# Fused two-layer transformer kernel: the fp4 rounding of the next rows in two halves, at two later places of the VectorE order

## The chip, the cores and the metric

The kernel runs on one NeuronCore of a Trainium2 chip. The metric is the device time of one execution in microseconds (us); the figure for a version is the median of several runs. Engines are named as the profile names them: PE is TensorE (matmuls), PEld its weight loads, DVE is VectorE, ACT is ScalarE, POOL is GpSimd, SP is SyncE. Each engine takes its own instructions strictly in the order in which they are written, and the engines wait for one another by semaphores.

## The reference, cut to what matters

Two layers over 4096 rows of 256 columns. The change touches only the first layer, and in it only the fp4 rounding of the normalized rows.

```python
xn = _layernorm(x, axis=-1)
x = x + _L0_attn_ref(xn, ...) + _L0_ffn_ref(xn, ...)

def fp4_quant_dequant(x):                      # blocks of 16 along the last dimension
    xb = x.reshape(shape[:-1] + (shape[-1] // BLOCK, BLOCK))
    scale = jnp.maximum(jnp.max(jnp.abs(xb), axis=-1, keepdims=True) / 6.0, 1e-12)
    idx = jnp.searchsorted(_MID, jnp.abs(xb / scale))
    q = _GRID[idx] * jnp.sign(xb / scale) * scale
def _L0_ffn_ref(x, w_gate, w_up, w_down):
    gate = fp4_linear(x, w_gate)               # x and w both rounded to fp4, 256 -> 704
    y = fp4_linear(x, w_up)
    h = jax.nn.silu(gate) * y
    return fp4_linear(h, w_down)               # h rounded to fp4 too, 704 -> 256
```

Beside it `_L0_attn_ref` computes, from the same `xn`, a linear attention (q, k, v, elu, a 256 x 256 sum), a layer norm, a gated feed-forward of width 682 and a second layer norm. The second layer (softmax attention, a light feed-forward and a routed heavy one) is not touched.

## The kernel before, in words

The program is a row of phases. `phase_kv` sums keys times values, `phase_mix` computes the rest of the first layer, `phase_project` and what follows it are the second layer. The change lies in `phase_mix` alone.

`phase_mix` works on groups of 512 rows, that is GROUP = 4 tiles of 128 rows, and there are NG = 8 groups. A group's work is cut into steps, and each engine has a list of them. PE and ACT follow the same table, `MIX_TURN`: a turn i of the loop does the rest of group i and, near its end, the first steps of group i + 1 ("ahead"). The loop runs seven turns; the last group's turn stands behind it and has no steps ahead. A head before the loop starts group 0. The steps on PE:

- `TX` (two): the four tiles of `xn` are transposed, for q. `XQ` t: tile t of the rounded rows `xq` is transposed. `Q` (two): the q projection. `F` 2t and 2t+1: the two halves of gate and up of the fp4 feed-forward for tile t.
- `N`: numerator and denominator of the linear attention. `TY`: the transposes of the normalized sum. `G` 0 to 5: gate and up of the other feed-forward, for all four tiles at once (`G` 5 has only 42 rows of weights). `HT` t: the transposes of the rounded hidden rows `hq` of tile t. `FD` t: the fp4 down projection. `D` t: the other down projection.

The end of a turn on PE reads: `F` 7, `FD` 2, `G` 4, `G` 5, `HT` 3, then `TX` 0, `TX` 1 of the next group, `FD` 3, `XQ` 0, `Q` 0, `Q` 1 (ahead), `D` 0, `F` 0 (ahead), `D` 1, `F` 1 (ahead), `XQ` 1 (ahead), `D` 2, `N` 0 (ahead), and so on. ACT copies every transpose from PSUM to SBUF and applies the activations, in the same order of steps; so its two activations for `G` 5 come before its copies for `HT` 3. A transpose step needs one of two PSUM buffers (`m_tp`), which ACT's copy of the step two places earlier frees.

DVE has an order of its own, written out by hand in `turn`:

- `norm_x`: the next group's `xn` (four instructions). `round_x`: its fp4 rounding, all four tiles in one go. That is ten instructions: `fp4_scales` (a max over blocks, and three small ones on the 64 block values) and `fp4_grid` (six over 1024 columns). It gives `xq_ready`, for which `XQ` waits.
- `gate_f(i, t, halves)`: the product `hf` of a tile's gate and up halves, after ACT has made them. `round_h(i, t)`: the fp4 rounding of `hf`, ten instructions of 704 columns; it gives `hq_ready`, for which `HT` t waits.
- `gate_g(i, n)`: the product `hT` for `G` n; all six are needed by `D` 0. `add_f(i, t)`: the residual plus the result of `FD` t, which also frees a PSUM bank (`m_out`). `q_elu`, `add_d`, `attend`, `variance`, `norm_y`: the short steps of attention and norms.

All instructions of a rounding wait for the one before (`o`, a running count), and `round_x` and `round_h` share the scratch tiles `qy` and `qm`.

Of the kernel before, what the change touches and what calls it, by code (L numbers as in the profile page):

```python
# [12 lines left out]
P = 128  # L13
C = 256
CC = C // P
GROUP = 4
N4 = GROUP * P
BLOCK = 16
# [510 lines left out]
def phase_mix(nc, T, NG):  # L529
# [4 lines left out]
    with ExitStack() as c:  # L534
# [16 lines left out]
        pair = [[c.enter_context(nc.psum_tensor(f"m_mm{k}{j}", [P, 512], F32)) for j in range(2)] for k in range(2)]  # L551
        outb = [c.enter_context(nc.psum_tensor(f"m_out{k}", [P, 512], F32)) for k in range(2)]
        names = dict(pair_ready=PAIRS, pair_free0=PAIRS // 2, pair_free1=PAIRS // 2, out_ready=OUTS, out_free0=OUTS // 2, out_free1=OUTS // 2,
                     turned=TURNS, turn_copied=TURNS, xn_ready=GROUP, xq_ready=1, qp_ready=CC, f_gated=8,
                     var_ready0=1, var_ready1=1, rstd_ready0=1, rstd_ready1=1, z_ready0=GROUP, z_ready1=GROUP, x1b_ready=GROUP, hT_ready=6, hq_ready=GROUP,
                     f_added=GROUP, y2_ready=GROUP, x_ready=GROUP)
        S = {n: Uses(sem("m_" + n), k) for n, k in names.items()}
# [8 lines left out]
        def _(pe):  # L566
# [21 lines left out]
            def step(kind, n, i):  # L588
# [7 lines left out]
                elif kind == "TY":  # L596
                    b = turn_for(i, kind, n)
                    for t in range(GROUP):
                        if n == 0:
                            pe.wait_ge(S["z_ready0"].sem, S["z_ready0"].now(i, t + 1))  # L600
                        last = pe.transpose(b[:, t, :], z[:, t, n * P:(n + 1) * P], T["ident"][:, :])
                    last.then_inc(S["turned"].sem, 1)
                elif kind == "Q":
                    b = pair_for(i, kind, n)
                    for ch in range(CC):
                        copied(i, "TX", ch)
                        last = pe.matmul(b[0][:, :], T["wqkv"][:, ch, n * P:(n + 1) * P], xT[:, ch, :], start=ch == 0, stop=ch == CC - 1)
                    last.then_inc(S["pair_ready"].sem, 1)
                elif kind == "XQ":
                    pe.wait_ge(S["xq_ready"].sem, S["xq_ready"].now(i, 1))  # L610
                    b = turn_for(i, kind, n)
                    for ch in range(CC):
                        last = pe.transpose(b[:, ch, :], xq[:, n, ch * P:(ch + 1) * P], T["ident"][:, :])
                    last.then_inc(S["turned"].sem, 1)
                elif kind == "F":
                    t, half = n // 2, n % 2
                    copied(i, "XQ", t)
                    b = pair_for(i, "F", t, half)
                    for j, wt in enumerate((T["wgq"], T["wuq"])):
                        for ch in range(CC):  # L620
                            last = pe.matmul(b[j][:, 0:HALF], xqT[:, t % 2, ch, :], wt[:, ch, half * HALF:(half + 1) * HALF],  # L621
                                             start=ch == 0, stop=ch == CC - 1)
                    last.then_inc(S["pair_ready"].sem, 1)
                elif kind == "N":
                    pe.wait_ge(S["qp_ready"].sem, S["qp_ready"].now(i, CC))
                    b = pair_for(i, kind, n)
                    for j in range(2):
                        t = 2 * n + j
                        for m in range(CC):
                            last = pe.matmul(b[j][:, 0:C + 1], qpT[:, m, t * P:(t + 1) * P],  # L630
                                             T["kv"][:, bass.ds(i // (NG // 2), 1), m, :].rearrange("p a e -> p (a e)"),
                                             start=m == 0, stop=m == CC - 1)
                    last.then_inc(S["pair_ready"].sem, 1)
                elif kind == "HT":
                    pe.wait_ge(S["hq_ready"].sem, S["hq_ready"].now(i, n + 1))
                    for part in range(2):
                        b = turn_for(i, "H", n, part)
                        for m, r0, rows in FB[4 * part:4 * part + 4]:
                            last = pe.transpose(b[0:rows, m % 4, :], hq[:, r0:r0 + rows], T["ident"][:, :])  # L639
                        last.then_inc(S["turned"].sem, 1)  # L640
                elif kind == "FD":
                    b = out_for(i, kind, n)
                    for m, r0, rows in FB:
                        copied(i, "H", n, m // 4)
                        last = pe.matmul(b[:, 0:C], hqT[0:rows, m, :], T["wdq"][0:rows, m, :], start=m == 0, stop=m == len(FB) - 1)  # L645
                    last.then_inc(S["out_ready"].sem, 1)
                elif kind == "G":
                    if n == 0:
                        copied(i, "TY", 1)
                    b = pair_for(i, kind, n)  # L650
                    _, r0, rows = GB[n]
                    for j, wt in enumerate((T["wg"], T["wu"])):
                        for ch in range(CC):
                            last = pe.matmul(b[j][0:rows, :], wt[:, ch, r0:r0 + rows], x1T[:, ch, :], start=ch == 0, stop=ch == CC - 1)  # L654
                    last.then_inc(S["pair_ready"].sem, 1)
                elif kind == "D":
                    pe.wait_ge(S["hT_ready"].sem, S["hT_ready"].now(i, 6))
                    b = out_for(i, kind, n)
                    for m, r0, rows in GB:
                        last = pe.matmul(b[:, 0:C], hT[0:rows, m, n * P:(n + 1) * P], T["wd"][0:rows, m, :], start=m == 0, stop=m == len(GB) - 1)  # L660
                    last.then_inc(S["out_ready"].sem, 1)
# [124 lines left out]
        def _(dve):  # L786
# [10 lines left out]
                                      T["rstd"][:, bass.ds(group * GROUP + t, 1)],  # L797
                                      ALU.subtract, ALU.mult).then_inc(S["xn_ready"].sem, 1)

            def round_x(i):  # L800
                dve.wait_ge(S["xn_ready"].sem, S["xn_ready"].now(i, GROUP))
                rows = xn[:, :, :].rearrange("p t c -> p (t c)")
                def before_out():
                    dve.wait_ge(S["turned"].sem, S["turned"].before(i, TURN_USE["XQ", GROUP - 1] + 1))
                fp4_scales(o, dve, rows, P, GROUP * C // BLOCK, xamax, xscale, xinv)
                fp4_grid(o, dve, rows, xq[:, :, :].rearrange("p t c -> p (t c)"), P, GROUP * C // BLOCK, xscale, xinv, qy, qm, before_out).then_inc(S["xq_ready"].sem, 1)

            def q_elu(i, m):
                _, pk, released = pair_of("Q", m)
# [53 lines left out]
            def gate_g(i, n):  # L863
                rows = GB[n][2]
                _, pk, released = pair_of("G", n)
                dve.wait_ge(S[f"pair_free{pk}"].sem, S[f"pair_free{pk}"].now(i, released + 1))
                dve.wait_ge(S["out_ready"].sem, S["out_ready"].before(i, OUT_USE["D", GROUP - 1] + 1))
                dve.tensor_tensor(hT[0:rows, n, :], tu[0:rows, n % 2, :], th[0:rows, n % 2, :], ALU.mult).then_inc(S["hT_ready"].sem, 1)
# [19 lines left out]
                dve.bn_stats(st[1][:, t, :], y2[:, t, :]).then_inc(o.sem, o.one())  # L888

            norm_x(0, 0)  # L890
            round_x(0)
            q_elu(0, 0); q_elu(0, 1)
            gate_f(0, 0, (0, 1)); round_h(0, 0)
            attend(0, 0); attend(0, 1)
# [5 lines left out]
            def turn(i, more=True):  # L900
                ahead = i + 1
                gate_f(i, 1, (0, 1))
                round_h(i, 1)
                add_f(i, 0)
                gate_f(i, 2, (0,))
                gate_g(i, 0); gate_g(i, 1)
                gate_f(i, 2, (1,))
                round_h(i, 2)
                add_f(i, 1)
                if more:  # L910
                    norm_x(ahead, ahead)
                gate_g(i, 2); gate_g(i, 3)
                gate_f(i, 3, (0,))
                if more:
                    round_x(ahead)
                gate_f(i, 3, (1,))
                round_h(i, 3)
                add_f(i, 2)
                gate_g(i, 4); gate_g(i, 5)
                add_f(i, 3)  # L920
                if more:
                    q_elu(ahead, 0); q_elu(ahead, 1)
                add_d(i, 0)
                if more:
                    gate_f(ahead, 0, (0,))
                add_d(i, 1)
                if more:
                    gate_f(ahead, 0, (1,))
                    round_h(ahead, 0)
                add_d(i, 2)  # L930
                if more:
                    attend(ahead, 0)
                add_d(i, 3)
                if more:
                    attend(ahead, 1)
                    variance(ahead, 0)
                variance(i, 1)
                if more:
                    norm_y(ahead, 0)
                norm_y(i, 1)  # L940
                dve.wait_ge(o.sem, o.n)
                dve.sem_clear(o.sem)
                o.clear()
# [1202 lines left out]
```

## Time and profile before

| | us |
|---|---|
| median of 3 runs | 2349.61 (2349.18 to 2350.59) |
| the profiled execution's own time | 2351.77 |
| its span, first to last instruction | 2350.0 |
| the stretch of `phase_mix` in it, first instruction of `norm_x` to the last `D` | 184.5 to 883.9 |

The profile is of one execution. Busy time and share of the span are given for each engine; a timeline merges consecutive instructions of the same line and shows in brackets how long the engine had been idle before them and which instruction released it. The granted clock of TensorE is given as a share of full speed: 1.00 is 2.4 GHz, 0.50 is 1.2 GHz.

### The profile page before, as it was taken

To read this page: it belongs to the slowest core of one execution; us is meant where nothing else is said; L and a number is where in the kernel's file an instruction comes from. 1 tells how busy PE (TensorE), PEld (TensorE's weight loads), DVE (VectorE), ACT (ScalarE), POOL (GpSimd) and SP (SyncE) were. 2 spreads that over 40 slices of the span, in tenths; PEclk is the share of its full clock that TensorE was granted. 3 is DMA by queue.
4 is the path that set the end of the run, shared out by engine and by line. 5 is a ranking of instruction groups with operands and counts; after the bars stand their busy time and mean duration, and the time that the engine had idled before them with its cause. 6 is when DMAs were issued, how large, how long until landed. Compare 5 with 4: busy or idle time off the path is not lost. (4 is left out here: it accounts for less than half of the span.)

```text
span 2350.0 us, 33452 instructions
## 1 busy us (share of the span) xinstructions
PE 2048.0 (87%) x10267; PEld 897.5 (38%) x10267; DVE 1018.7 (43%) x2359; ACT 1441.6 (61%) x2079; POOL 371.1 (16%) x407
## 2 busy tenths in 40 slices
PE   2886998989989994756648999999999999999998
PEld 1454555546555552434432222222222222222237
DVE  8566686686687665676751233214100000000002
ACT  2332323333233223555548999999999999999972
POOL 5111033033033034453520000000100000000000
PEclk8897999999999997778778999999999999999999
DMA  5100000000000000212121110011100010000104
GB/s 185 63 0 1 1 0 0 0 0 0 0 0 0 0 1 0 83 51 89 45 98 40 28 28 19 24 28 28 46 18 24 27 27 27 27 23 18 27 1 152
DMA packets 58921, 72.28 MB, mean 31 GB/s; under 512 B 12670, under 2 KB 50344, under 8 KB 58856
## 3 DMA queue, kind: packets, MB, share of 16 engines
q1 hardware_dynamic: 52584, 67.48, 9.3%
q10 hardware_dynamic: 5696, 2.38, 0.4%
q0 software_dynamic: 576, 1.57, 0.2%
q8 instruction: 39, 0.64, 0.1%
q14 instruction: 26, 0.21, 0.0%
HBM read 45.31 MB, written 26.08 MB: 30 GB/s over the span
## 5 line engine op out<-in xcount | busy, mean ns | idle before, releaser
L1592 ACT ACTIVATE s_e<-s_sc 128x1024 f32<-128x1024 f32 (+1 forms) x1056 | 980.2, 1003 | 53.8 <-PE s_sc L1623 46.4
L1623 PE MATMUL s_sc<-s_q,s_k 99*128 99x512 bf16 x2048 | 536.7, 383 | 26.2 <-DMA s_q<-softmax_shift 24.3
L1635 PE MATMUL s_ob<-s_e,s_v 128*32 128x512 f32 x4096 | 547.1, 606 | 0.1
L1623 PEld LDWEIGHTS s_sc<-s_q,s_k 99*128 99x128 bf16 x2048 | 158.5, 98 | 535.0 <-ACT s_e L1592 392.6
L1747 DVE COPY s_o<-s_ob 128x512 f32<-128x512 f32 x32 | 22.1, 691 | 675.1 <-PE s_ob L1635 675.1
L1635 PEld LDWEIGHTS s_ob<-s_e,s_v 128*32 128x32 f32 x4096 | 80.7, 108 | 218.3 <-ACT s_e L1592 129.8
L730 ACT ACTIVATE m_th<-m_mm,t_bg 128x512 f32<-128x512 f32 (+1 forms) x48 | 33.0, 687 | 144.0 <-PE m_mm L654 144.0
L1065 PE MATMUL p_tb<-p_identb,p_parts 128*128 128x128 bf16 x384 | 36.2, 260 | 93.1 <-POOL p_parts L1175 90.3
L720 ACT ACTIVATE m_tf<-m_mm 128x352 f32<-128x352 f32 x64 | 29.7, 463 | 129.4 <-PE m_mm L621 129.3
L1980 POOL DMA_INDIRECT x_rows<-o_routed,t_slot_row x4 | 3.9, 982 | 615.3 <-DVE o_routed L2048 615.3
L645 PE MATMUL m_out<-t_wdq,m_hqT 128*128 128x256 f32 (+1 forms) x384 | 97.3, 396 | 1.1 <-ACT m_hqT L677 1.1
L660 PE MATMUL m_out<-t_wd,m_hT 128*128 128x256 f32 (+1 forms) x384 | 94.5, 388 | 0.0
L621 PE MATMUL m_mm<-t_wgq,m_xqT 128*128 128x352 f32 x256 | 90.6, 477 | 3.9 <-DVEq L845 3.9
L654 PE MATMUL m_mm<-m_x1T,t_wg 128*128 128x512 f32 (+1 forms) x192 | 91.3, 598 | 0.0
L654 PE MATMUL m_mm<-m_x1T,t_wu 128*128 128x512 f32 (+1 forms) x192 | 90.2, 592 | 0.0
L677 ACT COPY m_hqT<-m_tp 128x512 f32<-128x512 f32 x64 | 24.3, 434 | 103.2 <-PE m_tp L639 103.2
L621 PE MATMUL m_mm<-t_wuq,m_xqT 128*128 128x352 f32 x256 | 87.2, 463 | 0.0
L645 PEld LDWEIGHTS m_out<-t_wdq,m_hqT 128*128 128x128 f32 (+1 forms) x384 | 72.4, 197 | 24.6 <-issue 12.2
L660 PEld LDWEIGHTS m_out<-t_wd,m_hT 128*128 128x128 f32 (+1 forms) x384 | 69.3, 189 | 23.8 <-issue 15.3
L820 DVE TENSOR_TENSOR m_hf<-m_tf,m_uf 128x352 f32<-128x352 f32 x64 | 44.5, 703 | 68.7 <-ACT m_uf L721 65.6
L1576 POOL DMA_INDIRECT t_gathered<-hn_rows,t_slot_row x4 | 4.1, 1034 | 440.1 <-DVE t_slot_row L1916 439.2
L1065 PEld LDWEIGHTS p_tb<-p_identb,p_parts 128*128 128x128 bf16 x384 | 30.0, 117 | 105.4 <-issue 93.5
(306 smaller groups left out, 2831.3 us busy)
## 6 DMA issues: line engine op xcount, KB each, us to landing
qk_parts<-p_partsT SPq DMA_DIRECT2D x48, 256.0 KB, 2.7
s_q<-qk_parts SPq DMA_DIRECT2D x192, 64.0 KB
s_k<-qk_parts SPq DMA_DIRECT2D x192, 64.0 KB
t_x<-in_L_attn_x SPq DMA_DIRECT2D x8, 512.0 KB, 3.8
hn_rows<-t_hn SPq DMA_DIRECT2D x8, 512.0 KB, 3.8
x_rows<-t_x SPq DMA_DIRECT2D x8, 512.0 KB, 4.6
t_v<-x_rows SPq DMA_DIRECT2D x8, 512.0 KB, 7.5
out<-t_v SPq DMA_DIRECT2D x16, 256.0 KB, 2.3
```

The source lines that it names most:

```text
L621: last = pe.matmul(b[j][:, 0:HALF], xqT[:, t % 2, ch, :], wt[:, ch, half * HALF:(half + 1) * HALF], start=ch == 0, stop=ch == CC - 1)
L645: last = pe.matmul(b[:, 0:C], hqT[0:rows, m, :], T["wdq"][0:rows, m, :], start=m == 0, stop=m == len(FB) - 1)
L654: last = pe.matmul(b[j][0:rows, :], wt[:, ch, r0:r0 + rows], x1T[:, ch, :], start=ch == 0, stop=ch == CC - 1)
L660: last = pe.matmul(b[:, 0:C], hT[0:rows, m, n * P:(n + 1) * P], T["wd"][0:rows, m, :], start=m == 0, stop=m == len(GB) - 1)
L677: return act.copy(dst, tp[n % 2][0:rows, 0:k, :])
L720: act.activation(tf[:, half, :], pair[pk][0][:, 0:HALF], ACT.Silu)
L730: act.activation(th[0:rows, n % 2, :], pair[pk][0][0:rows, :], ACT.Silu, bias=T["bg"][0:rows, n:n + 1])
L820: dve.tensor_tensor(hf[:, half * HALF:(half + 1) * HALF], tf[:, half, :], uf[:, half, :], ALU.mult).then_inc(S["f_gated"].sem, 1)
L1065: last = pe.transpose(tb[qk_][:, part, m, :], parts[:, t, part, at:at + P], identb[:, :])
L1592: act.activation(ex_of(s)[:, 0:n], sc[s % BANKS_][:, 0:n], ACT.Exp, scale=D ** -0.5).then_inc(S["exp_done"].sem, 1)
L1623: last = pe.matmul(sc[s % BANKS_][:, j * 512:(j + 1) * 512], ks[h][:, kt * P:(kt + 1) * P], qs[h][:, qc * 512:(qc + 1) * 512], start=True, ...
L1635: last = pe.matmul(ob[h][32 * qc:32 * qc + 32, :], vh[h][:, kt, :], ex_of(s)[:, j * 512:(j + 1) * 512], start=kt == 0, stop=kt == KT - 1)
```

## The change

- `round_x(i)` becomes `round_x(i, half)`: the same ten instructions over two tiles, 512 columns and 32 block values each. Half 0 does tiles 0 and 1, half 1 tiles 2 and 3. Each waits for its own tiles of `xn`, and for its own transposes of the group before.
- `xq_ready` counts two per group. On PE, `XQ` 0 and 1 wait for the first, `XQ` 2 and 3 for both.
- In DVE's turn the rounding no longer stands between the two halves of tile 3's gate. These, `round_h(i, 3)` and `add_f(i, 2)` come first, then half 0, then `gate_g` 4 and 5 and `add_f(i, 3)`, then half 1, then the two `q_elu` of the next group.
- In the head the two halves follow each other.

The diff of the parts above:

```diff
-                     turned=TURNS, turn_copied=TURNS, xn_ready=GROUP, xq_ready=1, qp_ready=CC, f_gated=8,
+                     turned=TURNS, turn_copied=TURNS, xn_ready=GROUP, xq_ready=2, qp_ready=CC, f_gated=8,
...
                 elif kind == "XQ":
-                    pe.wait_ge(S["xq_ready"].sem, S["xq_ready"].now(i, 1))
+                    pe.wait_ge(S["xq_ready"].sem, S["xq_ready"].now(i, n // 2 + 1))
...
-            def round_x(i):
-                dve.wait_ge(S["xn_ready"].sem, S["xn_ready"].now(i, GROUP))
-                rows = xn[:, :, :].rearrange("p t c -> p (t c)")
+            def round_x(i, half):
+                t0, blocks = 2 * half, 2 * C // BLOCK
+                dve.wait_ge(S["xn_ready"].sem, S["xn_ready"].now(i, t0 + 2))
+                rows, at = xn[:, t0:t0 + 2, :].rearrange("p t c -> p (t c)"), slice(half * blocks, (half + 1) * blocks)
                 def before_out():
-                    dve.wait_ge(S["turned"].sem, S["turned"].before(i, TURN_USE["XQ", GROUP - 1] + 1))
-                fp4_scales(o, dve, rows, P, GROUP * C // BLOCK, xamax, xscale, xinv)
-                fp4_grid(o, dve, rows, xq[:, :, :].rearrange("p t c -> p (t c)"), P, GROUP * C // BLOCK, xscale, xinv, qy, qm, before_out).then_inc(S["xq_ready"].sem, 1)
+                    dve.wait_ge(S["turned"].sem, S["turned"].before(i, TURN_USE["XQ", t0 + 1] + 1))
+                fp4_scales(o, dve, rows, P, blocks, xamax[:, at], xscale[:, at], xinv[:, at])
+                fp4_grid(o, dve, rows, xq[:, t0:t0 + 2, :].rearrange("p t c -> p (t c)"), P, blocks, xscale[:, at], xinv[:, at], qy, qm, before_out).then_inc(S["xq_ready"].sem, 1)
...
             norm_x(0, 0)
-            round_x(0)
+            round_x(0, 0)
+            round_x(0, 1)
...
                 gate_f(i, 3, (0,))
-                if more:
-                    round_x(ahead)
                 gate_f(i, 3, (1,))
                 round_h(i, 3)
                 add_f(i, 2)
+                if more:
+                    round_x(ahead, 0)
                 gate_g(i, 4); gate_g(i, 5)
                 add_f(i, 3)
                 if more:
+                    round_x(ahead, 1)
                     q_elu(ahead, 0); q_elu(ahead, 1)
```

DVE, late in a turn, behind `gate_g(i, 3)`: what follows the first half of tile 3's gate (`m_hf`) before. `m_xamax` to `m_xinv` and `m_qy` with 1024 columns are `round_x`.

```order
L820 TENSOR_TENSOR m_hf<-m_tf,m_uf 128x352
L801 ISA
L54 TENSOR_REDUCE m_xamax<-m_xn 128x64
L56 TENSOR_SCALAR m_xscale<-m_xamax 128x64
L58 RECIPROCAL m_xinv<-m_xscale 128x64
L60 TENSOR_SCALAR m_xinv<-m_xinv 128x64
L108 TENSOR_TENSOR m_qy<-m_xn,m_xinv 128x1024
```

The same place after the change; `m_amax` to `m_inv` and `m_qy` with 704 columns are `round_h(i, 3)`.

```order
L821 TENSOR_TENSOR m_hf<-m_tf,m_uf 128x352 x2
L828 REGISTER_ALU
L54 TENSOR_REDUCE m_amax<-m_hf 128x44
L56 TENSOR_SCALAR m_scale<-m_amax 128x44
L58 RECIPROCAL m_inv<-m_scale 128x44
L60 TENSOR_SCALAR m_inv<-m_inv 128x44
L108 TENSOR_TENSOR m_qy<-m_hf,m_inv 128x704
```

The ten instructions on `xn` are gone from here; the tile's two gate products and its rounding follow each other directly.

DVE, from the end of tile 3's rounding (`m_hq`) on, before: `add_f(i, 2)`, `gate_g` 4 and 5, `add_f(i, 3)`, `q_elu`.

```order
L120 TENSOR_TENSOR m_hq<-m_qy,m_scale 128x704
L872 REGISTER_ALU
L873 REGISTER_ALU
L874 ISA
L874 TENSOR_TENSOR m_mixed<-m_out,t_x 128x256
L866 REGISTER_ALU
L868 TENSOR_TENSOR m_hT<-m_tu,m_th 128x512
L868 TENSOR_TENSOR m_hT<-m_tu,m_th 42x512
L873 REGISTER_ALU
L874 ISA
L874 TENSOR_TENSOR m_mixed<-m_out,t_x 128x256
L810 ISA
```

The same place after the change, up to the first instructions of half 1.

```order
L120 TENSOR_TENSOR m_xq<-m_qy,m_xscale 128x512
L867 REGISTER_ALU
L869 TENSOR_TENSOR m_hT<-m_tu,m_th 128x512
L869 TENSOR_TENSOR m_hT<-m_tu,m_th 42x512
L874 REGISTER_ALU
L875 ISA
L875 TENSOR_TENSOR m_mixed<-m_out,t_x 128x256
L802 REGISTER_ALU
L54 TENSOR_REDUCE m_xamax<-m_xn 128x32
L56 TENSOR_SCALAR m_xscale<-m_xamax 128x32
```

Half 0 (its last instruction is the first row) now stands ahead of `gate_g` 4 and 5, and half 1 behind `add_f(i, 3)` and ahead of `q_elu`. PE's order is the same, and only the value for which `XQ` waits differs; here `FD` 3 and the next group's `XQ` 0:

```order
 L645 MATMUL m_out<-t_wdq,m_hqT 128x256 [waits m_turn_copied,m_out_free1]
 L645 MATMUL m_out<-t_wdq,m_hqT 128x256 [waits m_turn_copied] x5
-L610 REGISTER_ALU
+L610 ISA
 L582 ISA [waits m_xq_ready]
 L613 MATMUL m_tp<-t_ident,m_xq 128x128 [waits m_turn_copied]
```

Nothing moved among these rows; the register instruction computes the awaited count.

## Rows read from the trace of the kernel before

**Rows 1.** The page: busy us, share of the span and instruction count per engine

```profile
PE 2048.0 (87%) x10267; PEld 897.5 (38%) x10267; DVE 1018.7 (43%) x2359; ACT 1441.6 (61%) x2079; POOL 371.1 (16%) x407
```

**Rows 2.** Windows: one turn, from HT 3 to HT 3; length, busy us per engine

```profile
355.54:441.18 85.64, 78.15 (x281) 47.93 (x281) 62.96 (x117) 26.43 (x54) 20.77 (x22) 0.98 0.00 0
```

**Rows 3.** Waits of PE, 180 to 930 us: total us, times, longest

```profile
PE m_tp L639 <- DVE m_hq L120: 43.7, 15, 4.5
PE m_tp L613 <- DVE m_xq L120: 7.5, 1, 7.5
```

**Rows 4.** Timeline of PE: start, length, [idle before]; G 5, HT 3, next XQ 0

```profile
347.45 1.91 PE L654 MATMUL m_mm<-m_x1T,t_wg 128*42 128x512 f32 x4
...
355.54 1.28 PE L639 MATMUL m_tp<-t_ident,m_hq 128*128 128x128 f32 x6 [4.46 <-DVE m_hq L120]
...
361.98 0.44 PE L613 MATMUL m_tp<-t_ident,m_xq 128*128 128x128 f32 x2
```

**Rows 5.** Timeline of DVE over the same stretch

```profile
339.48 1.21 DVE L54 TENSOR_REDUCE m_xamax<-m_xn 128x64 f32<-128x1024 f32 x1
...
348.23 0.52 DVE L820 TENSOR_TENSOR m_hf<-m_tf,m_uf 128x352 f32<-128x352 f32 x1
...
355.40 0.42 DVE L874 TENSOR_TENSOR m_mixed<-m_out,t_x 128x256 f32<-128x256 f32 x1
356.21 1.71 DVE L868 TENSOR_TENSOR m_hT<-m_tu,m_th 128x512 f32<-128x512 f32 x2 [0.39 <-DVE m_mixed L874]
362.28 0.42 DVE L874 TENSOR_TENSOR m_mixed<-m_out,t_x 128x256 f32<-128x256 f32 x1 [4.36 <-PE m_out L645]
...
373.43 0.52 DVE L820 TENSOR_TENSOR m_hf<-m_tf,m_uf 128x352 f32<-128x352 f32 x1 [3.66 <-ACT m_uf L721]
```

**Rows 6.** Timeline of ACT: the last of tile 3's gate and up

```profile
341.58 0.45 ACT L721 COPY m_uf<-m_mm 128x352 f32<-128x352 f32 x1
```

**Rows 7.** Timeline of DVE: tile 0's second gate half, and the instruction behind its rounding

```profile
377.50 0.53 DVE L820 TENSOR_TENSOR m_hf<-m_tf,m_uf 128x352 f32<-128x352 f32 x1 [2.38 <-ACT m_uf L721]
...
384.69 0.42 DVE L884 TENSOR_TENSOR m_y<-m_out,m_z 128x256 f32<-128x256 f32 x1
```

**Rows 8.** DVE groups by form, 336.3 to 349.3 us: busy us, mean ns of one

```profile
L868 DVE TENSOR_TENSOR m_hT<-m_tu,m_th 128x512 f32<-128x512 f32 x2 | 1.4, 687 | 0.1
...
L108 DVE TENSOR_TENSOR m_qy<-m_xn,m_xinv 128x1024 f32<-128x1024 f32 x1 | 1.2, 1225 | 0.0
```

**Rows 9.** Timeline of the last group's turn: G 5, HT 3, ACT's copies for it, FD 3

```profile
863.39 1.91 PE L654 MATMUL m_mm<-m_x1T,t_wg 128*42 128x512 f32 x4
...
866.95 0.87 PE L639 MATMUL m_tp<-t_ident,m_hq 128*128 128x128 f32 x6
...
868.21 0.73 ACT L677 COPY m_hqT<-m_tp 128x512 f32<-128x512 f32 x2
...
868.83 0.27 ACT L706 COPY m_hqT<-m_tp 64x128 f32<-64x128 f32 x1
...
868.92 3.02 PE L645 MATMUL m_out<-t_wdq,m_hqT 128*128 128x256 f32 x12 [1.10 <-ACT m_hqT L677]
```

**Rows 10.** Windows from HT 3 to XQ 0, seven turns; the number before the last two is PEclk

```profile
441.18:447.60 6.42, 6.09 (x27) 4.77 (x27) 1.98 (x3) 2.08 (x5) 0.72 (x1) 0.73 0.00 0
526.80:534.76 7.96, 7.63 (x26) 5.89 (x27) 1.98 (x3) 2.07 (x5) 0.72 (x1) 0.59 0.00 0
...
sum 47.68, PE 45.36 PEld 35.36 DVE 13.89 ACT 14.52 POOL 5.06; mean PE 6.48 PEld 5.05 DVE 1.98 ACT 2.07 POOL 0.72
```

**Rows 11.** Timeline of the head: first instruction of round_x, XQ 0, first q_elu

```profile
185.88 1.22 DVE L54 TENSOR_REDUCE m_xamax<-m_xn 128x64 f32<-128x1024 f32 x1
...
194.70 0.69 PE L613 MATMUL m_tp<-t_ident,m_xq 128*128 128x128 f32 x2 [7.46 <-DVE m_xq L120]
...
200.13 0.69 DVE L813 SCALAR_TENSOR_TENSOR m_qpT<-m_eq,m_rq 128x512 f32<-128x512 f32 x1 [5.49 <-ACT m_rq L713]
```

**Rows 12.** Window of the head up to XQ 0; PEclk 0.50

```profile
183.00:194.70 11.70, 2.21 (x9) 1.48 (x9) 9.83 (x14) 1.17 (x2) 0.72 (x1) 0.50 0.00 1
```

## The prediction

> **What bounds the kernel now.** The page's first part comes first: PE is busy 87% of the span and DVE 43% [rows 1]. That is a mean over phases, so I took the windows of the phase that the change touches next: in a turn of 85.64 us PE is busy 78.15 and DVE 62.96 [rows 2]. PE is the bound there and DVE has some 22 us to spare, so a change of DVE's order is worth only what PE waits for it. The view of PE's waits says how much: 43.7 us in all on `hq`, 15 times, and once 7.5 us on `xq` [rows 3]. The timeline of PE shows where the long ones are: it has done `G` 5 and sits idle for 4.46 us ahead of `HT` 3 [rows 4]. This comes back, as 4.46 or 4.47, in all seven turns of the loop; the last group's turn, which rounds no next rows, has no such wait (its `HT` 3 stands 3.56 us behind the start of `G` 5, 866.95 - 863.39 [rows 9], against 355.54 - 347.45 = 8.09 in a loop turn [rows 4]). The timeline of DVE over the same stretch names the reason: tile 3's second gate half is only at 348.23, though ACT had its inputs done at 341.58 + 0.45 = 342.03 [rows 5, 6]; between them lies `round_x`, 348.23 - 339.48 = 8.75 us. Behind it DVE waits itself, among others 4.36 us for `FD` 3 and 3.66 for ACT's next gate [rows 5].
>
> **Tile 3 comes first.** The gate half can now start at about 342.06. From such a half to the instruction behind the rounding takes 384.69 - 377.50 = 7.19 us [rows 7], so `hq` is there at about 349.3. PE can begin `HT` 3 at 347.45 + 3.56 = 351.01, so the wait goes altogether, with 1.7 us to spare. Gain: 8.09 - 3.56 = 4.53 us a turn, times seven: **31.7 us**.
>
> **What half a rounding costs.** The trace has the same ten instructions at two widths. On 1024 columns they take 8.75 us, on 704 the 7.19 above less the gate's own 0.53, 6.66 [rows 7]. That is 2.09 us for 320 columns, 6.5 ns a column, so on 512 columns they take 8.75 - 512 x 0.0065 = 5.4 us. One of them can be held against a row: a tensor_tensor takes 1225 ns on 1024 columns and 687 on 512 [rows 8], 1.05 ns a column, and there are four of them beside a reduction and two tensor_scalars. Both halves are 10.8 in place of 8.75, that is 2.05 us more a turn on DVE and 14 us over seven turns. They cost nothing as long as they lie in DVE's own waits, of which the two above alone make 8.0 us a turn.
>
> The Trainium skill (VectorE: DVE Perf Modes, section "The TRN2 errata — SBUF-src ops pay a fixed extra latency per instruction") speaks against such a split: a large tile pays the fixed part once and many small ones pay it each. By its formula (N + 151) / 0.96 for fp32 tensor_tensor ten more instructions would be an estimated 1.6 us a turn, and, if they lay on the path, 11 us less of gain in all. The rows agree on the size, but they put it into DVE's idle time, so it takes nothing from the sum.
>
> **Half 0 and the wait of `XQ` 0.** `add_f(i, 2)` starts at about 349.25, the next instruction 0.81 us later (356.21 - 355.40 [rows 5]), so half 0 runs from 350.06 to about 355.5. Who waits: PE, in order, with `XQ` 0, and behind it Q, `D` 0 and everything else. When does PE get there? ACT takes `G` 5's two activations before its copies for `HT` 3, as in the last turn: the copies start 868.21 - 866.95 = 1.26 us behind `HT` 3 and the last is done at 868.83 + 0.27, that is 2.15 behind [rows 9]. The first copy takes about 0.6 and frees the buffer for `TX` 0, at 1.9 or so; two times four transposes at some 0.11 us each (an estimate; the six of `HT` 3 take 0.87 with the tail of the last [rows 9]) bring `FD` 3 to 2.8, and `FD` 3 takes 2.9 more at full clock (its 12 matmuls are 3.02 long in the timeline with the overlap [rows 9]). So `XQ` 0 stands 5.7 us behind `HT` 3, at 351.01 + 5.7 = 356.7, and half 0 is 1.2 us early. If a half cost as much as a 704-column rounding, 6.66 us, it would be just in time; if it cost 8.75, PE would wait 2.1 us.
>
> **The stretch from `HT` 3 to `XQ` 0 gets shorter.** Before, it takes 47.68 us over the seven turns, from 6.42 to 7.96 each, at a granted clock down to 0.59 [rows 10]: PE comes out of its idle time at 1.2 GHz and goes back to 2.4 GHz within the stretch. In the last turn, with no idle time before it, `HT` 3 is 0.87 us long and not 1.28 [rows 4, 9]. At 5.7 us a turn the seven make 39.9, so **7.8 us** more are gained. Had all seven been like the shortest, 6.42, it would be 5.0. The bounds of this term: 5.1 us a turn (an estimate: the copies 0.6 us earlier) if ACT's activations hold the copies up less than in the last turn (12.0 in all), and nothing, if ACT, and not the clock, sets the length.
>
> **`gate_g` 4 and 5, `add_f(i, 3)`, half 1.** The two products follow half 0 and end at about 357.1; `D` 0 is the first to need them, 3.7 us behind `XQ` 0, at 360.4. `FD` 3 ends at 356.6, so `add_f(i, 3)` starts at 357.1 and half 1 runs from 357.9 to 363.3. Queued behind it: `q_elu` (needed by `N` 0, 17 us behind `XQ` 0; done by 364.8), `add_d(0)` (frees the bank of `D` 2, over 14 us behind `XQ` 0; done by 365.6) and the next group's first gate half. That one waits for ACT until 373.43 - 361.98 = 11.45 us behind `XQ` 0 [rows 4, 5], that is 368.1. DVE is there some 2.5 us early, so from then on the turn is what it was, and the other wait of PE on `hq` in each turn, a short one, stays. `XQ` 2 needs half 1 some 30 us later. All at nothing.
>
> **The head.** `XQ` 0 is held up 7.46 us by the whole `round_x`, which starts at 185.88 [rows 11]. It now comes 8.75 - 5.4 = **3.35 us** earlier. Half 1 then ends at about 185.9 + 10.8 = 196.7, just when ACT has q ready (200.13 - 3.35 = 196.8 [rows 11]), so the shift is passed on whole. The granted clock is 0.50 here [rows 12], the lower level, and when it rises may differ by a microsecond or so.
>
> **The sum.** 31.7 + 7.8 + 3.35 = 42.9 us. The profiled execution took 2351.77 us (span 2350.0), so 2308.9 of its own time. The median of the runs is 2.2 us lower: 2306.7 if all of the sum holds for it, and 2349.6 - 40.1 = 2309.5 if its seven stretches were all like the shortest. I take **2308**.
>
> **The rivals.**
> - *The stretch behind `HT` 3 stays as long as it is.* For it: ACT now has `G` 5's activations to do there. Against: they cost 1.3 us in the last turn, and the clock gives back more. Gain 31.7 + 3.35 = 35.0: 2314.6. Chance 0.12.
> - *`XQ` 0 becomes the wait.* It would take a half that costs nearly as much as the whole, or POOL in the way; 2.1 us times seven less, gain 28.2: 2321. Against it: 687 ns for 512 columns is in the rows. Chance 0.04.
> - *The change doesn't do what it says: the wait only moves.* DVE would be the bound of the turn. Against it: 62.96 + 2.05 = 65.0 us busy in a turn that would be some 80. Time about 2349. Chance 0.03.
> - *Slower: half 1 makes the next group's tile 0 late.* It stands ahead of `add_d(0)` and of gate and rounding of tile 0, for which `HT` 0 and all of the next turn wait. Here DVE is 2.5 us early. The price is one for one beyond that, in each of seven turns, and it decides once seven times the excess eats the 42.9: from 2.5 + 6.1 = 8.6 us late, as if half 1 took 14 us. At 9.6 late it would be 7 us slower in all, 2357. Chance 0.03.
>
> **How the numbers follow.** The forecast has 0.78. Its own range is 2302 (12.0 in place of 7.8, and a microsecond or two of clock in the head) to 2311; the first rival is taken in up to 2316, which leaves out about 1 in 10. About 0.2%, 4.7 us, is what a measurement of this kernel can tell from no change. Faster 0.78 + 0.12 + 0.04 = 0.94, same 0.03, slower 0.03.
>
> **What the profile after would show.** Right: `HT` 3 at 3.56 us behind the start of `G` 5, with no idle time on `hq`; the stretch to `XQ` 0 at 5.7 us and clock 1.00; no wait of PE on `xq` in the loop; half roundings of 5.4 us; turns of 80 to 80.5 us; the wait on `xq` in the head 4.1 us. Wrong: a wait of PE on `xq` in every turn (then a half is dearer), a wait ahead of `D` 0 or of `HT` 0 that wasn't there (then what stands behind a half is late), or a clock below 1.00 behind `HT` 3.

## The result, and the profile after

| | before | changed |
|---|---|---|
| median of 6 runs, us | 2349.39 (2345.45 to 2351.8) | 2310.08 (2305.78 to 2311.1) |
| the profiled execution, us | 2351.77 | 2310.33 |
| its span, us | 2350.0 | 2308.6 |

The ratio is 0.983, 95% interval 0.9817 to 0.9843: faster by 39 us, or 1.7%. The page's first part, to be held against [rows 1]:

```profile
PE 2034.4 (88%) x10267; PEld 886.2 (38%) x10267; DVE 1026.7 (44%) x2439; ACT 1440.4 (62%) x2079; POOL 371.1 (16%) x407
```

DVE has 80 instructions and 8.0 us of busy time more (ten in the head and in each of seven turns), and the span is 41.4 us shorter. PE's busy time is 13.6 us less with the same instructions. A slow clock makes them longer, and 12.3 of the 13.6 us lie in the seven stretches from `HT` 3 to `XQ` 0 (45.36 us busy in [rows 10], 33.07 in the sum below). The waits of PE from 184 to 890 us, against [rows 3]:

```profile
PE m_tp L639 <- DVE m_hq L120: 12.5, 8, 4.4
PE m_tp L594 <- ACT m_hqT L677: 8.3, 7, 1.2
...
PE m_tp L613 <- DVE m_xq L120: 3.9, 1, 3.9
```

The seven long waits on `hq` are gone: 8 of 15 are left, one of 4.4 us in the head and short ones. There is one wait on `xq`, in the head. A wait of 1.2 us in each turn ahead of `TX` 0, for ACT's copies of `HT` 3, has taken a part of their place. Before, the same row read:

```profile
PE m_tp L594 <- ACT m_hqT L677: 2.3, 7, 0.3
```

The timeline of PE at the end of a turn, against [rows 4]:

```profile
338.19 1.91 PE L654 MATMUL m_mm<-m_x1T,t_wg 128*42 128x512 f32 x4
339.94 1.88 PE L654 MATMUL m_mm<-m_x1T,t_wu 128*42 128x512 f32 x4
341.75 0.87 PE L639 MATMUL m_tp<-t_ident,m_hq 128*128 128x128 f32 x6
343.81 1.13 PE L594 MATMUL m_tp<-t_ident,m_xn 128*128 128x128 f32 x8 [1.18 <-ACT m_hqT L677]
344.78 2.95 PE L645 MATMUL m_out<-t_wdq,m_hqT 128*128 128x256 f32 x12
347.66 0.44 PE L613 MATMUL m_tp<-t_ident,m_xq 128*128 128x128 f32 x2
```

`HT` 3 stands 341.75 - 338.19 = 3.56 us behind the start of `G` 5, where it was 8.09, and `XQ` 0 stands 5.91 behind `HT` 3. DVE over the same stretch, against [rows 5]:

```profile
339.18 0.89 DVE L120 TENSOR_TENSOR m_hq<-m_qy,m_scale 128x704 f32<-128x704 f32 x1
339.98 0.42 DVE L875 TENSOR_TENSOR m_mixed<-m_out,t_x 128x256 f32<-128x256 f32 x1
340.83 0.69 DVE L54 TENSOR_REDUCE m_xamax<-m_xn 128x32 f32<-128x512 f32 x1 [0.43 <-DVE m_mixed L875]
...
345.56 0.69 DVE L120 TENSOR_TENSOR m_xq<-m_qy,m_xscale 128x512 f32<-128x512 f32 x1
346.17 1.28 DVE L869 TENSOR_TENSOR m_hT<-m_tu,m_th 128x512 f32<-128x512 f32 x2
347.96 0.42 DVE L875 TENSOR_TENSOR m_mixed<-m_out,t_x 128x256 f32<-128x256 f32 x1 [0.51 <-PE m_out L645]
348.79 0.69 DVE L54 TENSOR_REDUCE m_xamax<-m_xn 128x32 f32<-128x512 f32 x1 [0.40 <-DVE m_mixed L875]
...
353.51 0.69 DVE L120 TENSOR_TENSOR m_xq<-m_qy,m_xscale 128x512 f32<-128x512 f32 x1
354.12 1.28 DVE L814 SCALAR_TENSOR_TENSOR m_qpT<-m_eq,m_rq 128x512 f32<-128x512 f32 x2
...
359.11 0.53 DVE L821 TENSOR_TENSOR m_hf<-m_tf,m_uf 128x352 f32<-128x352 f32 x1 [2.68 <-ACT m_uf L721]
```

`hq` is ready at 340.07, 1.7 us before PE wants it. A half takes 346.17 - 340.83 = 5.34 us, half 0 is ready at 346.25, 1.4 us before `XQ` 0, and DVE waits 2.68 us at the next group's first gate half. The windows of one turn, of the stretch from `HT` 3 to `XQ` 0 in a turn, and its sum over seven, against [rows 2, 10]:

```profile
422.32:502.87 80.55, 76.70 (x281) 46.76 (x280) 63.85 (x126) 26.25 (x54) 20.77 (x22) 1.00 0.00 0
...
341.75:347.66 5.91, 4.73 (x28) 3.59 (x27) 5.35 (x10) 3.12 (x7) 0.00 (x0) 1.00 0.00 0
...
sum 41.35, PE 33.07 PEld 25.11 DVE 37.46 ACT 21.85 POOL 0.00; mean PE 4.72 PEld 3.59 DVE 5.35 ACT 3.12 POOL 0.00
```

This turn is 80.55 us, and the granted clock is 1.00 in it. In the head `XQ` 0 starts at 191.14, against [rows 11]:

```profile
191.14 0.69 PE L613 MATMUL m_tp<-t_ident,m_xq 128*128 128x128 f32 x2 [3.92 <-DVE m_xq L120]
```

So the 41.8 us that the last group's `G` 5 starts earlier (821.57 against 863.39) are made of: the head up to the first `G` 5, 261.34 - 257.58 = 3.8; seven times 8.09 - 3.56 = 4.53, 31.7; and the stretches, 47.68 - 41.35 = 6.3. What follows the last `G` 5 takes 0.4 us more (2308.6 - 821.57 = 1487.0 against 2350.0 - 863.39 = 1486.6). This part has the same instructions from `phase_project` on in all twelve traces of this case, and it takes from 1483.2 us (the run with seven fillers below) to 1490.9 (the run with twelve). So a difference of a few us between two whole executions need not come from the change. The time from the first `G` 5 to the last is much steadier: 563.99 us in both traces of the changed kernel, and 564.15 in the run below in which only the head differs. It is the better measure of a change in the loop.

### The profile page after: what moved, and what is told of

The parts are those of the page before. It is cut to its first block and busy times, and to the rows that moved or that the text cites. A ratio compares the mean times of both kernels' runs of the same rounds, so it can differ in the third digit from the quotient of the medians.

```text
span 2308.6 us, 33555 instructions
## 1 busy us (share of the span) xinstructions
PE 2034.4 (88%) x10267; PEld 886.2 (38%) x10267; DVE 1026.7 (44%) x2439; ACT 1440.4 (62%) x2079; POOL 371.1 (16%) x407
```

## The experiments

**One whole rounding, moved.** The order alone, nothing halved:

```diff
                 gate_f(i, 3, (0,))
-                if more:
-                    round_x(ahead)
                 gate_f(i, 3, (1,))
                 round_h(i, 3)
                 add_f(i, 2)
+                if more:
+                    round_x(ahead)
```

> The kernel before with its whole round_x behind add_f(i, 2); nothing is halved. Theory (the order takes the wait ahead of HT 3 away, the halving lets XQ 0 come in time): HT 3 has no wait, XQ 0 waits for the whole rounding, (340.83 + 8.75) - 347.66 = 1.9 to 2.0 us in each of seven turns by the changed kernel's times, and the head keeps its wait of 7.5 us. Time 2310 + 7 x 2.0 + 3.6 = 2328 us. Rival (the halving is not needed, the order does it all): 2310 to 2314. Second rival (a wait of 2 us ahead of XQ 0 also brings the clock down): 2332 or more.

Measured: 2333.91 us, ratio to before 0.9937 (0.9922 to 0.9952). PE at the end of two turns:

```profile
347.60 0.88 PE L639 MATMUL m_tp<-t_ident,m_hq 128*128 128x128 f32 x6
...
355.65 0.43 PE L613 MATMUL m_tp<-t_ident,m_xq 128*128 128x128 f32 x2 [2.09 <-DVE m_xq L120]
355.92 3.63 PE L607 MATMUL m_mm<-m_xT,t_wqkv 128*128 128x512 f32 x8
...
271.52 5.33 PE L607 MATMUL m_mm<-m_xT,t_wqkv 128*128 128x512 f32 x8
```

`HT` 3 has no wait, and `XQ` 0 waits 2.1 us in each turn, as the theory says. But there is more: behind this wait the eight matmuls of Q take about 3.6 us in three turns and 5.3 in four, and the four are every second turn. The windows of 4 us behind `XQ` 0, one of each kind; the third number from the end is the granted clock:

```profile
271.25:275.25 4.00, 4.00 (x7) 1.84 (x8) 1.40 (x3) 0.74 (x2) 0.72 (x1) 0.59 0.00 0
355.65:359.65 4.00, 4.00 (x12) 2.06 (x13) 1.40 (x3) 2.08 (x3) 0.72 (x1) 1.00 0.00 0
```

So the second rival holds in four of the seven turns. First to last `G` 5 takes 586.0 us against 564.0 in the changed kernel; 7 x 2.1 + 4 x 1.7 = 21.5 of these 22.0 are explained. By the medians the order alone is worth about 15 us, and the halving behind it another 24, of which 3.6 are the head's.

**Both halves at the old place.** The changed kernel, with

```diff
                 gate_f(i, 3, (0,))
+                if more:
+                    round_x(ahead, 0)
+                    round_x(ahead, 1)
                 gate_f(i, 3, (1,))
...
-                if more:
-                    round_x(ahead, 0)
...
                 if more:
-                    round_x(ahead, 1)
                     q_elu(ahead, 0); q_elu(ahead, 1)
```

> The changed kernel with both halves at the old place, between the two halves of tile 3's gate. Theory: hq of tile 3 comes later by what two halves cost more than a whole, 2 x 5.25 - 8.75 = 1.75 us, so the wait ahead of HT 3 is 6.2 us; the head gains its 3.6. Time 2349.4 + 7 x 1.75 - 3.6 = 2358 us. Rival (halving is a gain by itself): 2346 or less.

Measured: 2367.78 us, ratio 1.0086 (1.007 to 1.0101), slower than before.

```profile
354.91 1.54 PE L639 MATMUL m_tp<-t_ident,m_hq 128*128 128x128 f32 x6 [6.38 <-DVE m_hq L120]
```

The wait ahead of `HT` 3 is 6.4 us; it grew by 1.9 a turn, and the stretch behind it is 7.6 us in every turn, where the mean was 6.8. That makes 19 us in seven turns where 12 were expected. Less the head's gain of 3.6 it would be 15.5, and the spans of the two profiled executions are 15.1 apart; the medians are 20 apart, and no trace shows where the rest lies. Halving in itself costs in the loop; there it pays only with the order.

**Half 1 directly behind half 0.**

```diff
                     round_x(ahead, 0)
+                    round_x(ahead, 1)
                 gate_g(i, 4); gate_g(i, 5)
                 add_f(i, 3)
                 if more:
-                    round_x(ahead, 1)
                     q_elu(ahead, 0); q_elu(ahead, 1)
```

> The changed kernel with half 1 directly behind half 0, ahead of gate_g 4 and 5. Theory: the two products of G 4 and 5 end at 346.17 + 5.25 + 1.3 = 352.7 in the changed kernel's times, where D 0 wants them at 351.37, so PE waits 1.4 us ahead of D 0 in seven turns: 2320 us. If half 1's place doesn't matter (all in idle time): 2310.

Measured: 2316.83 us, ratio 0.986 (0.9844 to 0.9877).

```profile
353.97 3.05 PE L660 MATMUL m_out<-t_wd,m_hT 128*128 128x256 f32 x12 [1.30 <-DVE m_hT L869]
```

The wait of 1.3 us ahead of `D` 0 is there in all seven turns, 9.1 us in sum. First to last `G` 5 takes 575.0 us, 11.0 more than in the changed kernel; the medians are 6.8 apart. So the place of half 1, behind `gate_g` 4 and 5, is worth 1.6 us a turn by the traces and some 7 to 11 us in all.

**A whole rounding in the head.** The changed kernel, with its head's two halves put back into one (`xq_ready` is raised twice):

```diff
-            round_x(0, 0)
-            round_x(0, 1)
+            round_first()
```

> The changed kernel with one whole rounding in the head; the loop is as changed. If the head's gain comes from the halving: XQ 0 of the first group waits 7.5 us again and starts at 194.7 (191.1 with halves), and the first HT 3 comes 3.6 to 3.8 us later; time 2314. If the head gains nothing by it: 2310.

Measured: 2312.21 us, ratio 0.9842 (0.9825 to 0.9858); the time alone can't tell this from 2310.08. The trace can:

```profile
194.63 0.69 PE L613 MATMUL m_tp<-t_ident,m_xq 128*128 128x128 f32 x2 [7.46 <-DVEq L815]
```

DVEq is VectorE's own sequencer, which here raises the semaphore a second time. `XQ` 0 waits 7.46 us again, and the first `G` 5 starts at 261.12, where it is 257.58 with halves, 3.5 us later.

**Tile 3's rounding later, two doses.** The changed kernel with three and with seven additional tensor_tensor of 704 columns ahead of `round_h(i, 3)`:

```diff
+            def fill(n):
+                for _ in range(n):
+                    dve.wait_ge(o.sem, o.n)
+                    dve.tensor_tensor(qy[:, 0:HF], qy[:, 0:HF], qm[:, 0:HF], ALU.add).then_inc(o.sem, o.one())
...
                 gate_f(i, 3, (1,))
+                if more:
+                    fill(3)          # fill(7) in the second
                 round_h(i, 3)
```

> The changed kernel with three additional tensor_tensor of 704 columns between tile 3's gate and its rounding, 2.8 us: hq comes 1.1 us behind the time at which PE wants it, so PE waits 1.1 us ahead of HT 3. ACT has done part of G 5's activations meanwhile, so XQ 0 would be only 0.4 us later, but half 0 is 2.8 us later too and ready 1.0 us behind that. Turn 1.4 us longer, time 2310 + 7 x 1.4 = 2320 us, with the clock at 1.00 behind HT 3. If an idle time of 1.1 us too brings the clock down, the stretch behind HT 3 is 6.4 us or longer, and the time 2325 or more.

> The changed kernel with seven additional tensor_tensor of 704 columns (0.93 us each, on the scratch tiles, the result is not used) between tile 3's gate and its rounding: hq is 6.5 us later, 4.8 us behind the time at which PE wants it. ACT has long done G 5's activations then. If the idle time and the clock behind it set the stretch from HT 3 to XQ 0, it is 6.4 to 8 us again at a granted clock of 0.6 to 0.75, and the time 2310 + 7 x (4.8 + 0.5 to 2) = 2347 to 2358. If ACT's work for G 5 sets it, the stretch is about 5.2 us, and the time 2310 + 7 x (4.8 - 0.7) = 2339.

Measured with three: 2323.26 us, ratio 0.989 (0.9873 to 0.9906). The waits and the window from `HT` 3 to `XQ` 0:

```profile
343.71 0.88 PE L639 MATMUL m_tp<-t_ident,m_hq 128*128 128x128 f32 x6 [1.03 <-DVE m_hq L120]
345.14 1.13 PE L594 MATMUL m_tp<-t_ident,m_xn 128*128 128x128 f32 x8 [0.55 <-ACT m_hqT L677]
...
349.98 0.43 PE L613 MATMUL m_tp<-t_ident,m_xq 128*128 128x128 f32 x2 [0.93 <-DVE m_xq L120]
```

```profile
343.71:349.98 6.27, 4.79 (x26) 3.59 (x27) 5.44 (x12) 2.33 (x6) 0.72 (x1) 1.00 0.00 0
```

There are three waits of 1.03, 0.55 and 0.93 us within 8 us, and the clock stays at 1.00, in all seven turns. A turn is 82.06 us, 1.5 more. Measured with seven: 2353.85 us, ratio 1.0022 (1.0012 to 1.0031).

```profile
264.58:271.05 6.47, 6.08 (x26) 4.67 (x27) 5.64 (x12) 2.08 (x5) 0.73 (x1) 0.74 0.00 0
350.82:358.76 7.94, 7.59 (x26) 5.89 (x26) 6.50 (x13) 2.08 (x5) 0.72 (x1) 0.59 0.00 0
...
sum 51.18, PE 48.73 PEld 37.89 DVE 43.39 ACT 14.53 POOL 5.09; mean PE 6.96 PEld 5.41 DVE 6.20 ACT 2.08 POOL 0.73
```

With a wait of 4.7 us ahead of `HT` 3 the stretch behind it is 6.47 to 8.04 us again, 51.18 in sum, at a granted clock of 0.58 to 0.74, though ACT has long done `G` 5. It is the idle time and the clock behind it that set the stretch, as the prediction had it. So the same kind of delay has two prices: 2.8 us of fillers cost 1.5 us a turn, and 6.5 us cost (864.48 - 256.22 - 564.0) / 7 = 6.3.

**A much dearer half 1.** Twelve tensor_tensor of 512 columns behind half 1:

```diff
                     round_x(ahead, 1)
+                    fill(12)         # of 512 columns
                     q_elu(ahead, 0); q_elu(ahead, 1)
```

> The changed kernel with twelve additional tensor_tensor of 512 columns (0.725 us each, 8.7 in all) behind half 1, ahead of q_elu: what a much dearer half 1 would do. The prediction's rule (one for one beyond 2.5 us, now 2.7 by the trace, up to the next group's first gate half): 6.0 us a turn, 2352 us. Rival rule, by the changed kernel's timeline: the second gate half has 2.4 us of idle time more and HT 0 another 1.3, and D 2's bank, freed by add_d(0), is late by 2.9: 3 us a turn, 2331 us, with PE waiting ahead of D 2.

Measured: 2340.95 us, ratio 0.9967 (0.9955 to 0.998), between the two times expected. DVE's row of the fillers, and PE's waits behind half 1 in two turns:

```profile
357.55 8.68 DVE L812 TENSOR_TENSOR m_qy<-m_qy,m_qm 128x512 f32<-128x512 f32 x12
```

```profile
283.14 3.02 PE L660 MATMUL m_out<-t_wd,m_hT 128*128 128x256 f32 x12 [2.09 <-DVEq L892]
...
295.64 1.82 PE L621 MATMUL m_mm<-t_wgq,m_xqT 128*128 128x352 f32 x4 [2.06 <-DVEq L851]
...
367.97 4.71 PE L660 MATMUL m_out<-t_wd,m_hT 128*128 128x256 f32 x12 [2.10 <-DVEq L892]
...
380.24 1.45 PE L621 MATMUL m_mm<-t_wgq,m_xqT 128*128 128x352 f32 x4 [0.25 <-DVEq L851]
```

PE waits 2.1 us ahead of `D` 2 in all seven turns, for the bank that `add_d(0)` frees. Then the turns differ. In four of them `D` 2 runs at its usual length, and PE waits 1.8 to 2.1 us once more, ahead of `F` 2, for the PSUM pair that `attend` frees (line 851 here). In the other three `D` 2 takes 4.5 to 4.7 us, the clock again, and the wait ahead of `F` 2 is 0.2 us in two of them and gone in the third. All seven turns are 84.2 to 84.8 us long, and the three with the slow `D` 2 are at the short end (84.2 to 84.3). So the slow clock behind the first wait does not lengthen them: DVE's list up to `attend` sets the turn. The two longest, 84.6 and 84.8, are those in which the clock fell behind the second wait (granted 0.57 over 4 us).

First to last `G` 5 takes 590.7 us against 564.0, that is 3.8 a turn more. The fillers are 8.68 us; DVE's own waits behind half 1 in the changed kernel take up 2.68 at the first gate half and 2.37 at the second, which leaves 3.63. So both rules were wrong. The prediction's put the threshold too low. The rival one had the wait ahead of `D` 2 but not the one ahead of `F` 2, and came to 3 us a turn. In the changed kernel PE waits ahead of `F` 2 already, 0.54 us in the turn looked at, so there is nothing to spare at this place.

**ACT's copies for `HT` 3 first.** The wait of 1.2 us ahead of `TX` 0 is new. Its cause would be that ACT does `G` 5's two activations before it copies `HT` 3, by the timeline of ACT in the changed kernel:

```profile
341.94 0.68 ACT L730 ACTIVATE m_th<-m_mm,t_bg 42x512 f32<-42x512 f32 x1 [2.29 <-PE m_mm L654]
342.52 0.67 ACT L732 ACTIVATE m_tu<-m_mm,t_bu 42x512 f32<-42x512 f32 x1
343.09 0.73 ACT L677 COPY m_hqT<-m_tp 128x512 f32<-128x512 f32 x2
```

In ACT's list alone the two steps change places, in the loop and in the last group's turn:

```diff
+            def copies_first(steps):
+                steps = list(steps)
+                at = steps.index(("G", 5, 0))
...
+                steps[at:at + 2] = steps[at + 1], steps[at]
+                return steps
...
-                for kind, n, ahead in MIX_TURN:
+                for kind, n, ahead in copies_first(MIX_TURN):
...
-            for kind, n, ahead in MIX_LAST:
+            for kind, n, ahead in copies_first(MIX_LAST):
```

> The changed kernel, only that ACT makes its copies for HT 3 ahead of its two activations for G 5. If these activations hold up TX 0 and FD 3 (the wait of 1.18 us ahead of TX 0 and of 1.10 ahead of the last FD 3), the copies start 0.7 us earlier behind HT 3, XQ 0 stands 5.2 and not 5.9 us behind HT 3 in seven turns, and the last group's FD 3 is 0.7 earlier: 8 x 0.7 = 5.6 us less, 2304.5. If the transposes themselves set it: 2310. If it makes XQ 0 wait for half 0 (ready 1.4 us early now) or D 0 for hT: between the two, with a wait there.

Measured: 2304.7 us, ratio to before 0.9813 (0.98 to 0.9827).

```profile
339.71 0.87 PE L639 MATMUL m_tp<-t_ident,m_hq 128*128 128x128 f32 x6
341.13 1.13 PE L594 MATMUL m_tp<-t_ident,m_xn 128*128 128x128 f32 x8 [0.55 <-ACT m_hqT L677]
...
344.98 0.44 PE L613 MATMUL m_tp<-t_ident,m_xq 128*128 128x128 f32 x2
```

`XQ` 0 stands 5.27 us behind `HT` 3 in place of 5.91, and no new wait appears; 0.55 us of the one ahead of `TX` 0 are left. To see the difference on one chip, both once more:

> The changed kernel again, to stand on one chip beside the version with ACT's copies for HT 3 first. 2310 us; in the trace the first G 5 to the last in 564.0 us, the stretch from HT 3 to XQ 0 at 5.91 in every turn.

> The version with ACT's copies for HT 3 ahead of its activations for G 5. By its first trace 0.63 us a turn and 0.5 in the last turn, 4.9 us in all: 2305, so 4 to 6 us below the changed kernel of the same chip, with the first G 5 to the last in 559.6 us. If the first time was only a good chip: within 2 us of it.

Measured: the changed kernel 2308.92 us (2304.44 to 2311.0), ratio 0.9823 (0.981 to 0.9837); copies first 2305.14 us (2303.22 to 2307.12), ratio 0.9806 (0.9793 to 0.9819). First to last `G` 5 takes 564.0 and 559.6 us. The medians are 3.8 us apart. The runs of the two overlap and so do the intervals, so it is the traces, which agree in all fourteen turns of this version, that show the gain of 0.64 us a turn; in the whole time it is likely rather than shown.

## Why the prediction was right, and where it was off

The forecast was 2308 us, and the median is 2310.08. The sum was 42.9 us. The two profiled executions are 41.4 apart, and the two medians 39.3.

- *The wait ahead of `HT` 3 goes altogether, 31.7 us.* `HT` 3 stands 3.56 us behind `G` 5 in every turn, as taken from the last group's turn, and that is 31.7 us. Seven fillers bring the wait back, and the time with it.
- *What half a rounding costs, 5.4 us.* 5.34 in the loop. The interpolation between the two widths held within 0.1 us. That these costs lie in idle time is shown by the run with both halves at the old place, where they don't: there they cost 1.9 us a turn.
- *Half 0 is 1.2 us early.* 1.4. The other side of this bound was priced too low: "if it cost 8.75, PE would wait 2.1 us", which gave 2321 for that rival, by the wait's length alone. With the whole rounding there PE waits 2.1 us, and in four of seven turns 1.7 more goes to the clock.
- *The stretch from `HT` 3 to `XQ` 0, 7.8 us.* This is the term that was mis-sized: 6.3. I had `XQ` 0 at 5.7 us behind `HT` 3, and it is at 5.91. `TX` 0 starts 343.81 - 341.75 = 2.06 behind `HT` 3, where I had 1.9, and `FD` 3 another 0.97 later, where I had 0.9. Over seven turns the 0.21 us are the 1.5 that the term is too large. The mechanism, clock and not ACT, is shown by the run with seven fillers, and ACT's part, 0.64 us, by the run with its copies first.
- *`gate_g` 4 and 5, `add_f(i, 3)` and half 1 at nothing.* So it is, with 2.68 us left at the next gate half (2.5 predicted). With half 1 ahead of `gate_g` it would have cost 1.6 us a turn.
- *The head, 3.35 us.* 3.56 at `XQ` 0, 3.8 at the first `G` 5.
- *The rival on the slower side* was priced by "one for one beyond 2.5 us". With DVE 8.68 us late PE loses 3.8 us a turn and not 6. One for one from 2.68 + 2.37 = 5.05 us on would give 3.6, since DVE waits once more ahead of the second gate half. One amount of delay fits this; no second one was tried. Nor is `HT` 0 what is late, as I had it, but `F` 2, for which `attend` must free a PSUM pair.
- *The median.* The profiled execution of before stood 2.4 us above its median, that of the changed kernel 0.3, and the sum was taken from the former. I named 2308, between the 2308.9 that the profiled execution gives and the 2306.7 of the median. The term that was too large, 1.5 us, and the 2.1 us between the two ways to take the difference both move the forecast below the result. That it is within 2.1 us of the median rests in part on this choice, and is to that extent luck.

## What to carry to other kernels

When an in-order engine is idle as a whole but others wait for it at one place, look at what stands in its list between the inputs being ready and the result being used, and move that behind the result; then cut the moved piece by what its first consumer needs, because only the part ahead of that consumer has a deadline. A turn of the same work that lacks the moved step, here the last group's, is a good source for the new time: it gave 3.56 us exactly. Price a new wait of the matmul engine with the clock behind it, not by its length alone, and ask whether another engine sets the turn anyway.

## What the runs showed of the hardware that I had not expected

A wait of only 2.1 us ahead of `XQ` 0, with another of 1.2 us some 4 us before it, was followed in four of seven turns by a granted clock of 0.59 to 0.61 over 4 us, and in the other three the clock stayed at 1.00; the same instructions stood in all seven, and the four were every second turn. With seven fillers and a wait of 4.7 us the clock fell in every turn, but from the second turn on the stretches take 7.9 to 8.0 us (granted 0.58 to 0.59) and 6.9 us (0.68) in turn. A wait of 2.1 us ahead of `D` 2 was followed by a lower clock in three of seven (`D` 2 takes 4.5 to 4.7 us in place of 3.0), and a wait of 1.8 to 2.1 us ahead of `F` 2 in two of four. Waits of 1.03, 0.55 and 0.93 us in one stretch left the clock at 1.00 in seven of seven. What decides between the turns is open; no run here tells it.
